# The first half in another order: VectorE empties the ramp's banks, A and the router are scaled and then transposed, q1 up to tile 8 and LN2 up to tile 5 are turned by TensorE

### What is the reference?

```python
def fake_quant(x, scale, zp):            # QMIN 0, QMAX 255
    q = jnp.clip(jnp.round(x / s + z), QMIN, QMAX)
    return (q - z) * s
...
q1 = fake_quant(x1, x1_scale, x1_zp)     # layernorm(x)   (2, 1024, 2048)
q2 = fake_quant(x2, x2_scale, x2_zp)     # ctx            (2, 2048, 2048)
return jnp.matmul(q1, q2)
...
logits = jnp.einsum('bsd,ed->bse', x, route_w)           # x: layernorm
topk_v, topk_idx = jax.lax.top_k(logits, 1)
route_weight = jax.nn.one_hot(topk_idx[..., 0], E, dtype=logits.dtype) * topk_v
h = jnp.einsum('bsd,erd->bser', x, A)                    # E = 8, R = 16
wh = route_weight[..., None] * h
out = jnp.einsum('bser,eor->bso', wh, Bw) * SCALING
...
x = x + jnp.tanh(g_xattn[0]) * _L0_xattn_ref(_layernorm(x, axis=-1), ctx_4096, ...)
x = x + jnp.tanh(g_ffn[0]) * _L0_ffn_ref(_layernorm(x, axis=-1), L0_ffn_route_w, L0_ffn_A, L0_ffn_Bw)
```

### What was edited?

q1 of tiles 5 to 8 and y of tiles 4 and 5 are turned by TensorE through the `turn` banks instead of by DMA transposes. VectorE, not ScalarE, empties the banks of q1 (tiles 3 to 8), A, the router and B. A and the router are scaled in place and then transposed with the unit matrix, where before they were multiplied by a diagonal one. Tile 1 in place of tile 0 lies in the third `c8` buffer, the statistics of x of tiles 0 and 1 come first, and the programs of SyncE, ScalarE, VectorE and TensorE for tiles 0 to 7 are ordered anew.

```diff
-QD = G + 1
-YP = {0: 0, 1: 1, 2: 2, 3: 3, T - 1: 4}
-TURNS = [("q", 0), ("q", 1), ("q", 2), ("q", 3), ("a", 0), ("b", 0), ("q", 4), ("y", 0), ("y", 1), ("y", 2), ("y", 3),
-         ("y", T - 1)]
-
-
-HOME = [7, 0, 1, 2, 3, 4, 0, 1, 2, 3, 4, 6, 7, 0, 1, 2]
+QD = TB + 1
+YD = 6
+YP = {0: 0, 1: 1, 2: 2, 3: 3, 4: 4, 5: 5, T - 1: YD}
+TURNS = [("q", 0), ("q", 1), ("q", 2), ("q", 3), ("a", 0), ("b", 0), ("q", 4), ("y", 0), ("y", 1), ("y", 2), ("q", 5),
+         ("y", 3), ("y", 4), ("q", 6), ("y", 5), ("q", 7), ("q", 8), ("y", T - 1)]
+
+
+HOME = [0, 7, 1, 2, 3, 4, 0, 1, 2, 3, 4, 6, 7, 0, 1, 2]
...
             def flip_q1(t):
 
-                sp.wait_ge(s_main_done, UNIT[(1 if t == QD else t - 2), NB - 1] + 1)
+                sp.wait_ge(s_main_done, UNIT[t - 2, NB - 1] + 1)
                 sp.wait_ge(s_q1_ready, t + 1)
                 sp.dma_start_transpose(q1T(t), q1[:, :]).then_inc(s_q1T_loaded, 16)
 
             def flip_high(t):
                 sp.wait_ge(s_h_done, t)
-                sp.wait_ge(s_yhi_made, t - G + 1)
+                sp.wait_ge(s_yhi_made, t - YD + 1)
                 sp.dma_start_transpose(yT[:, 0, :, :], yn[:, 0, :]).then_inc(s_yhiT_loaded, 16)
 
             def flip_low(t):
-                sp.wait_ge(s_ylo_made, t - G + 1)
+                sp.wait_ge(s_ylo_made, t - YD + 1)
                 sp.dma_start_transpose(yT[:, 1, :, :], yn[:, 1, :]).then_inc(s_yloT_loaded, 16)
 
             load_x(0)
@@ -367,24 +367,24 @@
             sp.wait_ge(s_b_turned, 4)
             load_x(5)
             load_ctx(18)
-            flip_q1(5)
             load_ctx(19)
             store(0)
+            load_x_after(6, 0)
             load_ctx(20)
+            store(1)
             load_ctx(21)
-            store(1)
-            load_x_after(6, 1)
-            flip_high(4)
-            load_ctx(22)
             store(2)
             load_x_after(7, 2)
-            flip_low(4)
+            load_ctx(22)
             load_ctx(23)
-            flip_q1(6)
+            store(3)
+            load_x_after(8, 3)
             load_ctx(24)
-            store(3)
-            late = {6: (25, 26, 27), 7: (28, 29, 30, 31)}
-            for t in range(6, T):
+            load_ctx(25)
+            load_ctx(26)
+            load_ctx(27)
+            store(4)
+            for t in range(7, T):
...
-            def take_q1T(t):
-                for half in range(2):
-                    act.wait_ge(s_q1T_turned, 2 * t + half + 1)
-                    act.activation(q1T(t)[:, half * KC // 2:(half + 1) * KC // 2, :].rearrange("p k m -> p (k m)"),
-                                   turnb[half], ACT.Copy).then_inc(s_q1T_act, 1)
-
-            def a_high(c):
-                act.wait_ge(s_a_turned, c + 1)
-                act.activation(WT[:, GK * c:GK * (c + 1), 0:ER], turn[c % 2][:, :].rearrange("p (k m) -> p k m", k=GK),
-                               ACT.Copy).then_inc(s_a_high, 1)
-
-            def take_b(c):
-                act.wait_ge(s_b_turned, c + 1)
-                act.activation(b_raw.rearrange("e (p j) -> e j p", j=KC)[:, 4 * c:4 * c + 4, :],
-                               turn[c % 2][:, :].rearrange("e (j p) -> e j p", j=4), ACT.Copy).then_inc(s_b_raw, 1)
-
...
             for piece in range(4, 9):
                 affine_ctx(piece)
             affine_x(3)
-            affine_ctx(9)
-            affine_ctx(10)
-            take_q1T(3)
-            affine_ctx(11)
-            affine_ctx(12)
-            a_high(0)
-            a_high(1)
-            affine_ctx(13)
-            a_high(2)
-            a_high(3)
+            for piece in range(9, 16):
+                affine_ctx(piece)
+            act.wait_ge(s_b_loaded, 16)
             act.wait_ge(s_r_turned, 1)
-            act.activation(WT[:, :, ER:WC], wp[:, 0:KC * E].rearrange("p (k m) -> p k m", k=KC),
-                           ACT.Copy).then_inc(s_r_high, 1)
-            affine_ctx(14)
-            affine_ctx(15)
-            act.wait_ge(s_b_loaded, 16)
             act.activation(b_perm.rearrange("p (j e r) -> p e j r", e=E, r=R),
                            b_nat.rearrange("p (e j r) -> p e j r", e=E, r=R), ACT.Copy).then_inc(s_b_permuted, 1)
-            take_b(0)
             affine_x(4)
-            take_b(1)
-            take_b(2)
-            take_b(3)
             norm_rows(0)
+            affine_ctx(16)
             act.wait_ge(s_consts, 4)
             act.wait_ge(s_bmax_step, 3)
             act.activation(BT[:, 0, :], b_raw, ACT.Identity, bias=zero[:, :], scale=bmax[:, 2:3]).then_inc(s_b_high, 1)
-            act.wait_ge(s_main_done, UNIT[0, NB - 1] + 1)
-            take_q1T(4)
             for g in range(4):
                 high_part(0, g)
             norm_rows(1)
-            affine_ctx(16)
             take_h(0)
+            affine_ctx(17)
             high_part(1, 0)
             high_part(1, 1)
-            affine_x(5)
             high_part(1, 2)
+            take_wh(0)
             high_part(1, 3)
             norm_rows(2)
-            affine_ctx(17)
-            take_wh(0)
             take_h(1)
-            affine_ctx(18)
+            affine_x(5)
             high_part(2, 0)
             high_part(2, 1)
-            affine_ctx(19)
+            affine_ctx(18)
             high_part(2, 2)
+            take_wh(1)
             high_part(2, 3)
             norm_rows(3)
             take_h(2)
-            take_wh(1)
-            affine_ctx(20)
+            affine_ctx(19)
             high_part(3, 0)
             high_part(3, 1)
+            take_wh(2)
             high_part(3, 2)
+            high_part(3, 3)
+            norm_rows(4)
+            take_h(3)
+            affine_x(6)
+            affine_ctx(20)
+            high_part(4, 0)
+            take_wh(3)
+            high_part(4, 1)
+            high_part(4, 2)
+            high_part(4, 3)
             affine_ctx(21)
-            high_part(3, 3)
-            take_wh(2)
-            take_h(3)
-            norm_split(4)
             affine_ctx(22)
-            take_wh(3)
-            affine_x(6)
             affine_ctx(23)
+            take_h(4)
+            norm_rows(5)
             affine_ctx(24)
-            for t in range(6, T):
+            affine_x(7)
+            take_wh(4)
+            for g in range(4):
+                high_part(5, g)
+            affine_ctx(25)
+            affine_ctx(26)
+            for t in range(7, T):
                 take_h(t - 2)
...
-            def a_low(c):
+            def take_a(c):
+                dve.wait_ge(s_a_turned, c + 1)
+                at_c = turn[c % 2][:, :].rearrange("p (k m) -> p k m", k=GK)
+                high = WT[:, GK * c:GK * (c + 1), 0:ER]
+                dve.tensor_copy(high, at_c).then_inc(s_a_high, 1)
                 dve.wait_ge(s_a_high, c + 1)
-                dve.tensor_tensor(WT[:, GK * c:GK * (c + 1), WC:WC + ER],
-                                  turn[c % 2][:, :].rearrange("p (k m) -> p k m", k=GK),
-                                  WT[:, GK * c:GK * (c + 1), 0:ER], ALU.subtract).then_inc(s_a_low, 1)
+                dve.tensor_tensor(WT[:, GK * c:GK * (c + 1), WC:WC + ER], at_c, high, ALU.subtract).then_inc(s_a_low, 1)
+
+            def take_router():
+                dve.wait_ge(s_r_turned, 1)
+                at_r = wp[:, 0:KC * E].rearrange("p (k m) -> p k m", k=KC)
+                dve.tensor_copy(WT[:, :, ER:WC], at_r).then_inc(s_r_high, 1)
+                dve.wait_ge(s_r_high, 1)
+                dve.tensor_tensor(WT[:, :, WC + ER:2 * WC], at_r, WT[:, :, ER:WC], ALU.subtract).then_inc(s_r_low, 1)
+
+            def take_b(c):
+                dve.wait_ge(s_b_turned, c + 1)
+                dve.tensor_copy(b_raw.rearrange("e (p j) -> e j p", j=KC)[:, 4 * c:4 * c + 4, :],
+                                turn[c % 2][:, :].rearrange("e (j p) -> e j p", j=4)).then_inc(s_b_raw, 1)
 
             def spread_scales():
...
             scale_of(rmax, r_nat, s_rmax_step)
-            dve.tensor_scalar(diag8[:, :], idf[0:E, 0:E], rmax[:, 2:3], None, ALU.mult).then_inc(s_r_scale, 1)
+            dve.tensor_scalar(r_nat, r_nat, rmax[:, 2:3], None, ALU.mult).then_inc(s_r_scaled, 1)
             add_main(0, 2)
             unit_terms(1, 2)
-            a_low(0)
-            a_low(1)
+            for c in range(4):
+                take_a(c)
             add_main(1, 2)
             unit_terms(2, 2)
-            a_low(2)
-            a_low(3)
+            take_router()
             add_main(2, 2)
-            dve.wait_ge(s_r_high, 1)
-            dve.tensor_tensor(WT[:, :, WC + ER:2 * WC], wp[:, 0:KC * E].rearrange("p (k m) -> p k m", k=KC),
-                              WT[:, :, ER:WC], ALU.subtract).then_inc(s_r_low, 1)
             unit_terms(3, 2)
             add_main(3, 2)
             stats1(4)
             unit_terms(0, 3)
             add_main(0, 3)
             stats2_sum(0)
+            take_b(0)
             unit_terms(1, 3)
+            take_b(1)
             add_main(1, 3)
             stats2_sum(1)
```

(279 more changed lines are left out.)

60 lines of the change are left out of this document (25 added, 35 removed).

### What does the profiler show before the change?

How to read it: one execution, slowest core, us unless ns; L and a number is a source line. 1 busy time by engine, 2 the same in 40 slices (tenths; PEclk the granted TensorE clock), 3 DMA queues, 4 the chain that set the end, 5 groups by cost and what they waited for, 6 DMA issues and landing times.

```text
span 469.6 us, 5380 instructions
## 1 busy us (share of the span) xinstructions
PE 365.0 (78%) x1983; PEld 191.2 (41%) x2006; DVE 295.7 (63%) x587; ACT 202.9 (43%) x155; POOL 129.7 (28%) x210
## 2 busy tenths in 40 slices
PE   0369799959778785953791397999999999999774
PEld 0134347535545452521350153545455454554441
DVE  2555467226856675725275069687797877968554
ACT  1685543537556562333365757144150531503040
POOL 1555541143220010312046046142342422320010
PEclk9989899779989997985797599999999999999996
DMA  8999681512204757689967826967678676474222
GB/s 321 394 351 373 216 320 47 183 42 92 91 9 126 268 198 236 195 229 229 258 213 211 248 91 157 207 150 229 124 214 204 165 229 123 136 180 91 89 89 89
DMA packets 91536, 87.07 MB, mean 185 GB/s; under 512 B 69732, under 2 KB 70756, under 8 KB 87396
## 3 DMA queue, kind: packets, MB, share of 16 engines
q1 hardware_dynamic: 91488, 86.58, 62.1%
q10 hardware_dynamic: 12, 0.00, 0.0%
HBM read 52.49 MB, written 16.78 MB: 148 GB/s over the span
## 4 chain that ended last, share of the span: by engine, by line
PE 45%; ACT 14%; DVE 14%; DMA 10%; issue 8%; POOL 5%; SPq 2%; ACTq 0%; DVEq 0%
PE main L1164 28%; DMA stage<-in_ctx 9%; DVE bn L750 4%; PE outp L1227 4%; ACT x L549 3%; PE outp L1228 3%; PE outp L1229 3%; PE hp L1186 3%; ACT y L603 2%; ACT c L537 2%; SPq L338 2%; ACT yn L599 2%; DVE bn L850 1%; ACT q L543 1%; DVE yT L859 1%
## 5 line engine op out<-in xcount | busy, mean ns | idle before, releaser
L1164 PE MATMUL main<-q,qa 128*128 128x512 bf16 x874 | 217.8, 396 | 15.1 <-POOL q L467 9.6
L1164 PEld LDWEIGHTS main<-q,qa 128*128 128x128 bf16 x896 | 88.8, 101 | 119.4 <-issue 14.5
L903 DVE SCALAR_TENSOR_TENSOR xs<-outp,tsc,xs 128x512 f32<-128x512 f32 x52 | 38.1, 743 | 50.9 <-PE outp L1229 50.5
L537 ACT ACTIVATE c<-stage,zpc,inv 128x2048 int8<-128x2048 f32 x24 | 49.8, 2087 | 43.6 <-DMA stage<-in_ctx 43.6
L847 DVE SCALAR_TENSOR_TENSOR xs<-main,cc,xs 128x512 f32<-128x512 f32 x52 | 38.8, 746 | 33.9 <-PE main L1164 33.9
L467 POOL CAST q<-c 128x2048 bf16<-128x2048 int8 x24 | 46.1, 1934 | 50.4 <-ACT c L537 33.8
L1227 PE MATMUL outp<-BT,whT 128*128 128x512 f16 x64 | 27.0, 422 | 38.2 <-ACT whT L612 35.8
L608 ACT ACTIVATE hs<-hp 128x136 f32<-128x136 f32 x16 | 4.5, 283 | 114.2 <-PE hp L1190 114.2
L453 POOL TENSOR_SCALAR ve<-mv 128x1 f32<-128x1 f32 x16 | 5.6, 349 | 149.5 <-DVE mv L854 149.5
L477 POOL CAST q<-x 128x2048 bf16<-128x2048 int8 x12 | 33.7, 2812 | 44.8 <-ACT x L549 44.8
L1186 PE MATMUL hp<-WT,yT 128*128 128x272 f16 x256 | 38.4, 281 | 4.1 <-DVE yT L859 4.1
(11 more groups left out here) (121 smaller groups left out, 413.6 us busy)
## 6 DMA issues: line engine op xcount, KB each, us to landing
stage<-in_ctx SPq DMA_DIRECT2D x24, 1024.0 KB, 6.6
xs<-in_x SPq DMA_DIRECT2D x13, 1024.0 KB, 6.9
out<-xs SPq DMA_DIRECT2D x12, 1024.0 KB, 4.8
yT<-in_ctx SPq DMA_DIRECT2D x4, 1024.0 KB, 8.0
y<-in_ctx SPq DMA_DIRECT2D x4, 1024.0 KB, 7.0
c<-in_x SPq DMA_DIRECT2D x3, 1024.0 KB, 7.5
out<-c SPq DMA_DIRECT2D x3, 1024.0 KB, 3.9
c<-in_L_ffn_A SPq DMA_DIRECT2D x1, 1024.0 KB, 11.6
```

The costliest lines, as they stand in the source:

```text
L537: act.activation(c8_of(piece), place(piece), ACT.Identity, bias=zpc[:, 1:2], scale=inv[:, 1:2])\
L903: dve.scalar_tensor_tensor(out=xcol(t, g * NW, (g + 1) * NW), in0=outp[g % 2][:, :], scalar=tsc[:, t:t + 1], in1=xcol(t, g * NW, (g + 1) * ...
L1164: last = pe.matmul(mainp[n % 2][:, :], q1T(t)[:, k, :], q2[:, nb, k, :], start=(k == 0), stop=(k == KC - 1))
```

### How fast was the old version?

| what | before |
| --- | --- |
| median of 3 runs (lowest, highest) | 474.97 us (472.12, 476.38) |
| profiled execution, its own time | 471.39 us |
| its span | 469.6 us |
| busy PE, DVE, ACT, POOL | 365.0, 295.7, 202.9, 129.7 us |
| PE busy in 150-175, 175-200, 200-225, 225-250, 250-275, 275-300 us | 21.0, 17.6, 10.6, 21.1, 8.7, 21.9 us |
| granted clock in the same stretches | 1.00, 0.86, 0.68, 0.91, 0.66, 1.00 |
| DMA share in the same stretches | 0.59, 0.73, 0.96, 0.80, 0.66, 0.63 |

### What was expected?

From the ramp's end to the batch switch TensorE wasn't taken as the limit: it waits for ScalarE, whose context pieces come late behind DMA transposes in SyncE's queue. 475 - 24 - 5 + 6 = 452 us, range 437 to 470.

### Did it help?

The edit saved 8.2% of the run time.

| what | before | after |
| --- | --- | --- |
| median (lowest, highest) of 4 runs each | 473.55 us (470.37, 476.38) | 435.31 us (430.86, 436.62) |
| ratio after / before, 95% interval | | 0.9178 (0.9084 to 0.9271) |
| profiled execution's own time, span | 471.39, 469.6 us | 430.86, 428.7 us |
| busy PE, DVE, ACT, POOL | 365.0, 295.7, 202.9, 129.7 us | 352.6, 313.4, 193.5, 130.4 us |

Here and in the experiments, medians and ratios leave out runs that lie more than 1.5% above the fastest run of the same kernel.

A forecast was written before the change was run, and what follows sets the result against it.

The forecast's parts named there:

- waits of the middle: Between 165 and 300 us: TensorE's waits for whT from ScalarE, 32.4 us in four, of which 24 us come back.
- added work: TensorE's added turns, 5.0 us for q1 and 3.6 us for y, and six VectorE evictions; 6 us counted as exposed.
- the ramp's term: In the ramp: cheaper turning saves 3.2 us for the router and 1.8 us for A's four groups, together 5 us.
- Context pieces late behind DMA transposes: SyncE's queue: pieces are issued behind DMA transposes; without eight of them pieces 20 to 27 land earlier, whT waits shrink.
- The forecast's bound of 42 us: SyncE's queue: the eight DMA transposes taken out free at most 8 x 5.3 = 42 us.
- the four waits for whT: Between 165 and 300 us TensorE waits 32.4 us for whT from ScalarE; 24 us were expected back.
- The way to the other side: Tiles 4 to 8: VectorE's in-order bank emptying stalls TensorE some 4 us each, 482 us; chance of slower 0.11.

The follow-up runs named there:

- the ramp parts alone: Kernel before, with piece 15 widened ahead of tile 4's scales, early statistics of tiles 0 and 1, A and router scaled then transposed: 457.16 us, ratio 0.978.

### Why was the prediction right in its direction and too small?

The kernel was forecast at 452 us, range 437 to 470, as 475 - 24 (waits of the middle) - 5 (ramp) + 6 (added work). It measured 435.31 us, just below the range: 38.2 us were won where 23 were forecast. The ramp is the largest part of what was won. In the traces, tile 3 ended 20.0 us earlier, tiles 4 to 6 took 19.8 us less together, and 1.1 us came behind the last tile.

- **The step that failed is the ramp's term.** It was sized by TensorE's passes alone: the router's 32 passes in 4.97 us, A's groups in 0.89 us each, 5 us saved in all. The passes did shrink about as forecast (router 1.10 us, A 0.46 us a group), but the ramp got 20.0 us shorter. Its last add starts at 97.98 us in place of 117.99. The larger causes are places in the orders of engines, to which the forecast gave nothing. With context piece 15 widened by GpSimd ahead of the scales of x tile 4, and nothing else changed, that add came 8.5 us earlier, 6.9 us by this swap and 1.6 us by a higher clock ahead of it, and the kernel took 465.79 in place of 469.30 us. With the first statistics also put ahead of the parameters, and A and the router scaled and then transposed, it came 17.2 us earlier and the kernel took 457.16 us. By the starts of the adds in that run, the early statistics gave about 3.3 us and the turning of A and the router about 5.4, near the 5 forecast. These 15 us of ramp that the forecast didn't have are the main cause of the miss.
- **The wait that held the ramp was in the trace and wasn't read.** The waits of TensorE put 9.6 us on GpSimd's widening, 4.75 of them on piece 15. The chain there goes from an add on VectorE over four statistics, GpSimd's scales and the widening to TensorE, 91.26 to 99.00 us. The change moves this call, and the scales of tile 1, in GpSimd's program. The description of the change names the programs of the other four engines as ordered anew and leaves GpSimd's out. A start order counted too: the first add came at 28.34 in place of 33.26 us.
- **TensorE's clock had no term.** In the ramp the granted clock was 0.91 before, 0.95 with piece 15 alone, 0.97 with the other ramp parts and 0.98 after, and TensorE was busy 86.3, 82.6, 77.3 and 75.1 us. TensorE stood for piece 15 from 94.25 to 99.00 us, and the clock in 95 to 105 us was about 0.66; with piece 15 ahead, and no such stand, it was 1.00. How much of the whole gain is the clock's isn't separated, and part of it is chance: the same 32 passes of the router, ahead of any difference between the programs, took 4.97 us at 0.71 in one trace and 3.66 us at 1.00 in another.
- **The middle's net size came out by luck.** 24 us of waits less 6 us of added work, 18 net, stand against 19.8 us measured in tiles 4 to 6. But the waits were counted from 165 us on, behind nearly all of tile 4 (119 to 168 us), to which the forecast gave nothing and which won 9.3. The tiles behind it, 5 to 7, gave 10.5 in place of the 18.
- **Context pieces late behind DMA transposes: the mechanism is there, at a smaller size.** With seven transposes of the same size put back into the queue of the kernel after, and nothing waiting for them, ScalarE's wait for the pieces in tile 6 rose from 7.6 to 19.5 us (24.2 in the kernel before), tile 6 took 38.0 in place of 30.5 us and the kernel 441.47 us. So they account for about 7.5 us of the middle. The forecast's bound of 42 us took 5.3 us a transpose, which is the time from issue to landing. In the kernel before, SyncE's queue went on after 2.0 us behind the one in tile 4 and after 1.9 to 6.8 us behind the others, 32 us for the eight. With SyncE's waits for producers put back alone, in the order of the kernel after, the kernel took 435.96 us, and with both 441.94 us.
- **Another wait of tile 6 wasn't counted.** TensorE stood 3.5 us there for q1 itself, which a DMA transpose was bringing, and in the kernel after it doesn't. With the 7.5 us this would make up the tile's 10.7; it isn't shown by a run. The Trainium skill, "VectorE: DVE Perf Modes", section "The three transpose paths", gives 390 ns for a 128 x 128 block of bf16 on TensorE and 1309 ns by DMA. The traces agree on which is cheaper, at other sizes: eight such blocks of q1 take TensorE 0.63 us, and one DMA transpose of sixteen blocks takes 5.6 us from issue to landing.
- **Tile 4 is open for the most part.** With the ramp parts alone it grows from 48.3 to 50.8 us, and in the kernel after it takes 39.0. Moving three calls in ScalarE's program, with all DMA transposes in place, gave 3.8 of these 11.8 us (457.16 to 452.96 us for the kernel). In the other 8.0 us TensorE is busy 5.5 us less. Groups of y and h of tile 0 now run within the ramp and the clock is higher (1.00 for 0.93); how the 8.0 us divide isn't shown.
- **The longest wait stayed.** Of the four waits for whT, the 16.1 us in tile 7 became 14.0 us, and tile 7 takes 40.3 us in both kernels. 24 of 32.4 us were forecast to come back and 9.2 did. In the 14.0 us ScalarE still stands 4.8 us for a context piece (6.4 before); for the rest it quantises and widens pieces of the second batch, which stand ahead of whT in its program. In tile 5 the wait for whT fell from 5.5 to 1.7 us and the tile takes as long as before: TensorE is busy 4.1 us more there, with the turns that it took over.
- **The way to the other side didn't come.** It had VectorE's new evictions stall TensorE by 4 us in each of tiles 4 to 8, 482 us in all. These terms don't give 482: 20 us on top of 452 are 472, and 496 if the 24 don't come back either. VectorE is busy 17.7 us more over the run, but tiles 5, 7 and 8 take as long as before to 0.2 us (tile 8 22.7 us in both), and tiles 4 and 6 less.

### What carries over to other kernels?

Where an engine waits, follow the wait to the producer's program and look at what stands ahead of the awaited call there: one small operation that waits for somebody else, placed ahead of the call that is needed, cost 6.9 us of the ramp here on the least busy engine. Size a reordering by such waits, tile by tile at a fixed event, and not by the busy time of the operations that it changes. Compare two traces also where their programs are still the same: the 1.6 us between them there were the clock's and not the change's. Before a gain is put down to a resource, put the load back by itself: seven idle transposes gave back 7.5 us, where 24 had been forecast, out of a bound of 42 from the times of landing (8 x 5.3 us).

### What did the runs show of the hardware?

- A DMA transpose holds the issuing queue itself. With seven transposes added to the kernel after, in tile 6, where the DMA share was 1.00, a load of 1 MB let SyncE's queue go on after 0.4 to 0.6 us and a transpose of 0.5 MB after 5.4 to 7.3 us. Over that whole run it was 1.7 to 9.1 us for a transpose, and for a single load of a piece 0.4 to 2.5 us.
- It is dear in packets too. The seven added transposes raised the packets of the queue from 74848 to 89408, 2080 each, and in 168 to 208.6 us one took 8.6 us from issue to landing where a context piece of twice the bytes took 6.4:

```profile
stage<-in_ctx SPq DMA_DIRECT2D x4, 1024.0 KB, 6.4
...
yn<-BT SPq DMA_TRANSPOSE x4, 8.6
```

  The Trainium skill, "Advanced Engine Details and Errata", section "X-Bar Transpose (TRN2)", has transposes as fast as regular DMAs. The measurement here differs for tiles of 128 x 2048 two-byte numbers moved within the core's own memory beside loads, and it decides.
- float32 data multiplied by a diagonal matrix ran as 32 matmuls for 16 blocks of the router, and as transposes with the unit matrix as 16, and 4.97 us became 1.10 us. Part of that is the clock: it was granted at 0.71 during the 4.97 us. In the run with piece 15 alone the same 32 took 3.66 us at 1.00.
